# Fused attention and MLP block on one core: order and place of the exactness checks of the MLP's weights, and the first loads and stores split over two queues

## The edit

It has three parts.

1. The pieces are checked in another order, those of wh2 first (`CHECK_ORDER`). Their 16 checks stand at units 8 to 23 of block 5. The other 28 stand at units 8 and 16 of blocks 6 to 19. Six pieces may be under way (`PIECES`). The first late ScalarE exponential waits for the 16 checks of wh2 alone, and block 6 has late units too (`LATE_BLOCKS` from 6).
2. ScalarE's queue issues the constant tables, the first three of which are waited for at the beginning and the other five later. SyncE's queue begins with x. VectorE quantises the first block of x ahead of the weights' statistics, and TensorE transposes it (`BEFORE[0]`) ahead of its set-up products; the transposed signs go through PSUM bank 4 instead of 7.
3. Four of the eight key stores of block 1 go to ScalarE's queue. SyncE's queue loads the first queries before the constants' store, and then, behind a wait for that store, constants and keys of the first quarter; ScalarE's queue does the same for the second quarter.

```diff
-LATE_BLOCKS = range(7, NB_ALL - 1)
+LATE_BLOCKS = range(6, NB_ALL - 1)
...
-CHECK_UNITS = [_u for _u in range(166, 260) if _u % KT not in (0, 1, KT - 1)][:WCHUNKS]
+CHECK_ORDER = sorted(range(WCHUNKS), key=lambda _n: not sum(WPIECES[:2]) <= _n < sum(WPIECES[:3]))
+CHECK_UNITS = [_u for _u in range(168, 190)][:WPIECES[2]] + [KT * _b + _u for _b in range(6, 30) for _u in (8, 16)]
+CHECK_UNITS = CHECK_UNITS[:WCHUNKS]
+PIECES = 6
...
+        def store_keys(eng, g, p):
+            for half in range(2):
+                for u in range(2):
+                    eng.dma_start(KSD[...], khl[:, p, half, ...]).then_inc(k_out[g], 16)
...
-                for p in range(2):
+                for p in range(int(g == 1), 2):
+                    store_keys(sp, g, p)
...
                     if LATE_NUMBER[unit] == 0:
-                        act.wait_ge(weights_checked, WCHUNKS)
+                        act.wait_ge(weights_checked, WPIECES[2])
...
-            piece, ready = weight_piece(True, n)
-            v.wait_ge(wc_in[n % 2], 16 * (n // 2 + 1))
+            piece, ready = weight_piece(True, CHECK_ORDER[n])
+            v.wait_ge(wc_in[n % PIECES], 16 * (n // PIECES + 1))
...
         def _(sp):
-            for dst, src in ((ident, ...), ..., (s12, ...)):
-                sp.dma_start(dst, src).then_inc(consts_in, 16)
+            load_x(sp, 0)
             for k, w in enumerate(("Wqkv", "Wo")):
                 sp.dma_start(W[:, k, :, :], ...).then_inc(weights_in, 16)
-            load_x(sp, 0)
             load_x(sp, 1)
             for v in BEFORE:
                 store_setup(sp, *v)
-                if v == (KM, 0, 1):
-                    for g in range(2):
-                        sp.wait_ge(k_out[g], 128)
-                    for q in range(2):
-                        load_keys(sp, first, q)
+                if v == (KG, 1, 1):
                     sp.wait_ge(q_out[0], 64)
                     sp.wait_ge(qn_out[0], 16)
                     load_queries(sp, first, 0, 0)
+                if v == (KM, 0, 1):
                     sp.wait_ge(consts_out[0], 16)
-                    for q in range(2):
-                        load_consts(sp, first, q)
+                    load_consts(sp, first, 0)
+                    for g in range(2):
+                        sp.wait_ge(k_out[g], 128)
+                    load_keys(sp, first, 0)
...
             for n in range(WCHUNKS):
-                pool.wait_ge(first["probs_free"], IN_RING[CHECK_UNITS[n]] - 3)
-                if n >= 2:
-                    pool.wait_ge(weights_checked, n - 1)
-                pool.dma_start(weight_piece(True, n)[0], ...).then_inc(wc_in[n % 2], 16)
+                pool.wait_ge(first["probs_free"], IN_RING[CHECK_UNITS[n]] - PIECES + 1)
+                if n >= PIECES:
+                    pool.wait_ge(weights_checked, n - PIECES + 1)
+                m = CHECK_ORDER[n]
+                pool.dma_start(weight_piece(True, m)[0], ...).then_inc(wc_in[n % PIECES], 16)
...
         def _(act):
+            for dst, src in ((ident, ...), (gblk, ...), (UTt, ...)):
+                act.dma_start(dst, src).then_inc(consts_in, 16)
+            for dst, src in ((bias, ...), (rotk, ...), (rotq, ...), (s3, ...), (s12, ...)):
+                act.dma_start(dst, src).then_inc(tables_in, 16)
             for v in BEFORE:
                 setup_act(act, *v)
+                if v == (KG, 1, 1):
+                    store_keys(act, 1, 0)
+            act.wait_ge(consts_out[0], 16)
+            load_consts(act, first, 1)
+            for g in range(2):
+                act.wait_ge(k_out[g], 128)
+            load_keys(act, first, 1)
             first_act(act, first)
...
         def _(v):
-            v.wait_ge(consts_in, 16 * 8)
+            v.wait_ge(consts_in, 16 * 3)
             v.tensor_copy(identb[:, :], ident[:, :]).then_inc(dve_set, 1)
+            at_first = Steps(v, dve_s)
+            quantise(v, at_first, 0)
             v.memset(ones[:, :], 1.0).then_inc(dve_set, 1)
...
-            s = Steps(v, dve_s)
-            quantise(v, s, 0)
+            v.wait_ge(tables_in, 16 * 5)
+            s = at_first
             for k in BEFORE:
                 setup_dve(v, s, *k)
```

More of the change, by code:

```diff
@@ L221, in postln_block @@
         MISCB = MISC.bitcast(BF16).rearrange("p (a b) -> p a b", b=P)
+        SGNB = PS[:, 4, :].bitcast(BF16).rearrange("p (a b) -> p a b", b=P)
         W = TD[:, 0:1024].rearrange("p (w c d) -> p w c d", w=2, d=D)
@@ L227, in postln_block @@
         wc16 = [qTb[:, 4 * k:4 * k + 4, :].rearrange("p a b -> p (a b)") for k in range(2)]
-        consts_in, weights_in, x_in = sem("consts_in"), sem("weights_in"), [sem(f"x_in{k}") for k in range(2)]
+        consts_in, tables_in, weights_in, x_in = sem("consts_in"), sem("tables_in"), sem("weights_in"), [sem(f"x_in{k}") for k in range(2)]
         dve_set, pe_set = sem("dve_set"), sem("pe_set")
@@ L242, in postln_block @@
         w_count = {True: [1, 1, 16 * WPIECES[2], 1], False: [16] * 4}
-        wc_in, dve_w, weights_checked = [sem(f"wc_in{k}") for k in range(2)], sem("dve_w"), sem("weights_checked")
+        wc_in, dve_w, weights_checked = [sem(f"wc_in{k}") for k in range(PIECES)], sem("dve_w"), sem("weights_checked")
         stored = sem("stored")
@@ L615, in setup_dve @@
                     rotate_queries(v, s, n)
+        def store_keys(eng, g, p):
+            for half in range(2):
+                for u in range(2):
+                    eng.dma_start(KSD[2 * g + u, (1 - p) * DK:(2 - p) * DK, half * (N // 2):(half + 1) * (N // 2)].rearrange(
+                        "f (c k) -> c f k", c=8), khl[:, p, half, u * 256:(u + 1) * 256].bitcast(F32)).then_inc(k_out[g], 16)
         def store_setup(sp, what, i, g):
@@ L778, in check_dve @@
             v.nop().then_inc(weights_checked, 1)
-            if n + 1 in itertools.accumulate(WPIECES) and ready is not w_in[True][2]:
+            if CHECK_ORDER[n] + 1 in itertools.accumulate(WPIECES) and ready is not w_in[True][2]:
                 v.nop().then_inc(ready, 1)
@@ L1261, in _ @@
         def _(sp):
-            for dst, src in ((ident[:, :], a["ident"]), (gblk[:, :], a["mask"]), (UTt[:, :], a["UT"]),
-                             (rotq[:, :, :, :], a["rotq"]), (rotk[:, :, :], a["rotk"]), (bias[:, :], a["bias"]),
-                             (s3[:, :], a["s3"]), (s12[:, :, :], a["s12"])):
-                sp.dma_start(dst, src).then_inc(consts_in, 16)
+            load_x(sp, 0)
             for k, w in enumerate(("Wqkv", "Wo")):
                 sp.dma_start(W[:, k, :, :], a[w].rearrange("(c p) d -> p c d", p=P)).then_inc(weights_in, 16)
-            load_x(sp, 0)
             load_x(sp, 1)
@@ L1307, in _ @@
             for n in range(WCHUNKS):
-                pool.wait_ge(first["probs_free"], IN_RING[CHECK_UNITS[n]] - 3)
-                if n >= 2:
-                    pool.wait_ge(weights_checked, n - 1)
-                pool.dma_start(weight_piece(True, n)[0], a["mlp"][:, n * QW:(n + 1) * QW]).then_inc(wc_in[n % 2], 16)
+                pool.wait_ge(first["probs_free"], IN_RING[CHECK_UNITS[n]] - PIECES + 1)
+                if n >= PIECES:
+                    pool.wait_ge(weights_checked, n - PIECES + 1)
+                m = CHECK_ORDER[n]
+                pool.dma_start(weight_piece(True, m)[0], a["mlp"][:, m * QW:(m + 1) * QW]).then_inc(wc_in[n % PIECES], 16)
             pool.wait_ge(late_free, len(LATE))
@@ L1324, in _ @@
         def _(pe):
-            pe.wait_ge(consts_in, 16 * 8)
+            pe.wait_ge(consts_in, 16 * 3)
+            pe.wait_ge(dve_set, 1)
+            setup_pe(pe, *BEFORE[0])
             pe.wait_ge(dve_set, 3)
@@ L1340, in _ @@
                     for r in range(DC):
-                        ins = pe.transpose(MISCB[:, k * 4 + c * 2 + r, :], WSG[:, k, r, c * P:(c + 1) * P], identb[:, :])
+                        ins = pe.transpose(SGNB[:, k * 4 + c * 2 + r, :], WSG[:, k, r, c * P:(c + 1) * P], identb[:, :])
             ins.then_inc(pe_set, 1)
             pe.wait_ge(dve_set, 13)
-            for v in BEFORE:
+            for v in BEFORE[1:]:
                 setup_pe(pe, *v)
@@ L1362, in _ @@
         def _(act):
+            for dst, src in ((ident[:, :], a["ident"]), (gblk[:, :], a["mask"]), (UTt[:, :], a["UT"])):
+                act.dma_start(dst, src).then_inc(consts_in, 16)
+            for dst, src in ((bias[:, :], a["bias"]), (rotk[:, :, :], a["rotk"]), (rotq[:, :, :, :], a["rotq"]),
+                             (s3[:, :], a["s3"]), (s12[:, :, :], a["s12"])):
+                act.dma_start(dst, src).then_inc(tables_in, 16)
             for v in BEFORE:
                 setup_act(act, *v)
+                if v == (KG, 1, 1):
[5 more added lines that the diff above has]
+            load_keys(act, first, 1)
             first_act(act, first)
@@ L1411, in _ @@
             v.tensor_copy(sgn[:, :, :, :].rearrange("p w c d -> p (w c d)"),
-                          MISCB[:, 0:8, :].rearrange("p a b -> p (a b)")).then_inc(dve_set, 1)
```

(5 more changed lines are left out.)

## The computation

```
proj = quant4(x) @ ternary(Wqkv).T + b
q = proj as (n, head, dk);  k = v = proj as (head, n, dk)
q, k = rotary(q), rotary(k)
att  = (q @ U) @ (k @ U).T / sqrt(dk)
y    = softmax(att) @ v
x    = layernorm(x + quant4(y) @ ternary(Wo).T)
h    = silu(x @ w1.T * s1) * (x @ w2.T * s2)
h    = gelu(h @ h1.T * s);  h = gelu(h @ h2.T * s)
out  = layernorm(x + h @ w3.T * s3)
```

## Where the time went without the edit

| | us |
|---|---|
| median of 3 runs | 2681.32 (2679.83 to 2683.38) |
| profiled execution, its own time | 2680.78 |
| its span | 2679.0 |
| TensorE busy | 2522.4 (94%) |
| ScalarE busy | 2018.6 (75%) |
| VectorE busy | 1735.6 (65%) |
| mean granted TensorE clock | 0.975 of full |

### One profiled run, no edit

One profiled execution on the slowest core, in us unless ns is written; L12 is line 12 of the kernel. 1 busy time (PEld: TensorE's weight loads), 2 busy tenths in 40 slices (PEclk: granted clock), 3 DMA queues, 4 the chain that ended last, 5 costly groups with the idle time before them and its releaser, 6 DMA issues.

```text
span 2679.0 us, 41386 instructions
## 1 busy us (share of the span) xinstructions
PE 2522.4 (94%) x15898; PEld 1096.6 (41%) x15898; DVE 1735.6 (65%) x2465; ACT 2018.6 (75%) x2234; POOL 32.3 (1%) x64
## 2 busy tenths in 40 slices
PE   3799999489999999999999999999959999999998
PEld 2222222122222222222222222222228888888887
DVE  7354344658777887777887777877425556556563
ACT  1799999489999999999999999999943232222222
POOL 0000001100000000000000000000100000000000
PEclk8899999789999999999999999999979999999999
DMA  2544446553333243332433324333620011110100
GB/s 94 104 105 96 108 116 132 111 85 75 69 71 68 57 76 66 71 68 57 80 62 70 68 61 78 63 68 69 124 50 8 1 24 23 23 23 0 23 8 17
DMA packets 99991, 172.34 MB, mean 64 GB/s; under 512 B 30896, under 2 KB 56528, under 8 KB 99808
## 3 DMA queue, kind: packets, MB, share of 16 engines
q1 hardware_dynamic: 91168, 154.16, 28.3%
q0 software_dynamic: 8640, 15.73, 3.0%
HBM read 144.34 MB, written 25.49 MB: 63 GB/s over the span
## 4 chain that ended last, share of the span: by engine, by line
PE 81%; ACT 5%; issue 5%; DMA 4%; DVE 3%; SPq 1%; ACTq 0%; DVEq 0%; POOLq 0%
PE PS L690 31%; PE PS L660 22%; PE PS L1045 17%; PE PS L1030 5%; ACT PB L738 4%; PE PS L1057 2%; PE PS L675 2%; DMA wh2r<-in_mlp 1%; DMA wh1r<-in_mlp 1%; ACT EXP L738 1%; PE PS L454 1%; PE PS L450 1%; DVE yq L774 1%; DVE same L776 1%; DMA w3r<-in_mlp 0%
## 5 line engine op out<-in xcount | busy, mean ns | idle before, releaser
L738 ACT ACTIVATE PB<-PS 128x1024 f32<-128x1024 f32 x1856 | 1733.7, 1142 | 84.4 <-PE PS L660 81.5
L690 PE MATMUL PS<-PB,V 128*17 128x512 f32 x7424 | 981.1, 600 | 47.7 <-DVE accS L803 46.8
L660 PE MATMUL PS<-QSL,KSL 49*128 49x512 f32 x3904 | 841.1, 470 | 29.2 <-DMA QSL<-QSD 16.0
L660 PEld LDWEIGHTS PS<-QSL,KSL 49*128 49x128 f32 x3904 | 352.5, 184 | 950.7 <-ACT PB L738 855.9
L761 DVE SCALAR_TENSOR_TENSOR EXP<-EXP 128x1024 f32<-128x1024 f32 x288 | 352.8, 1225 | 9.9
L1120 ACT ACTIVATE hfr<-PS,s 128x512 f32<-128x512 f32 x128 | 86.8, 689 | 300.4 <-PE PS L1045 300.3
L690 PEld LDWEIGHTS PS<-PB,V 128*17 128x17 f32 x7424 | 123.2, 95 | 328.4 <-issue 217.9
L1045 PE MATMUL PS<-hidden_ar,wh1r 128*128 128x512 f32 x1024 | 237.5, 391 | 0.0
L749 DVE TENSOR_SCALAR EXP<-PS 128x512 f32<-128x512 f32 x192 | 132.6, 690 | 159.0 <-PE PS L675 156.5
L1045 PE MATMUL PS<-hidden_br,wh2r 128*128 128x512 f32 x1024 | 235.3, 390 | 0.0
L1045 PEld LDWEIGHTS PS<-hidden_br,wh2r 128*128 128x128 f32 x1024 | 191.7, 188 | 39.5
(11 more groups left out here) (149 smaller groups left out, 1458.0 us busy)
## 6 DMA issues: line engine op xcount, KB each, us to landing
KSL<-KSD SPq DMA_DIRECT2D x256, 256.0 KB
KSL<-KSD SPq DMA_DIRECT2D x256, 128.0 KB
QSL<-QSD SPq DMA_DIRECT2D x64, 132.0 KB
KSD<-khl SPq DMA_DIRECT2D x64, 128.0 KB
QSD<-qhl SPq DMA_DIRECT2D x32, 256.0 KB
wh2r<-in_mlp POOLq DMA_DIRECT2D x32, 256.0 KB, 3.1
xg<-in_x SPq DMA_DIRECT2D x8, 512.0 KB, 6.2
QSL<-QSD SPq DMA_DIRECT2D x64, 64.0 KB
```

The source lines that it names most:

```text
L660: ins = pe.matmul(PS[:, 2 * (pair % SLOTS) + e, :], KSL[r, q % 2, s, k * P:(k + 1) * P], QSL[r, b % 2, s, :], start=True, stop=True, tile_ ...
L690: ins = pe.matmul(ACC[i * VW:i * VW + DK + 1, :], V17[:, HT * h + u, c, :], probs[:, (i % 2) * QW:(i % 2 + 1) * QW], start=kt == 0, stop=k ...
L738: act.activation(probs, PS[:, slot:slot + 2, :].rearrange("p a b -> p (a b)"), ACT.Exp).then_inc(at["probs_ready"], 1)
```

## On the chip

New time over old: 0.9867, so faster.

| | before | changed |
|---|---|---|
| median of the runs, us | 2680.57 (4 runs) | 2644.98 (2643.33 to 2646.28, 4 runs) |
| ratio, 95% interval | | 0.9867 (0.985 to 0.9884) |
| profiled execution, span | 2679.0 | 2641.5 |
| mean granted clock | 0.975 | 0.984 |

What follows compares the result with a forecast made beforehand. ScalarE was taken to bound the attention blocks, with TensorE only just ahead in two stretches and two stalls behind VectorE's checks. 52.2 - 14.0 + 4.9 + 1.5 = 44.6 us off gave 2636.7 us; range 2619 to 2647.

Steps and rivals of the forecast that it cites:

- Part 1: Blocks 5 to 7: moving most MLP weight checks out of blocks 5 and 6 removes TensorE's stalls before the transposes; gain 52.2 us.
- Rival C: Block 5: VectorE still late to the transpose, or key loads late behind six pieces; up to 2645.6 us, chance 0.10.
- Part 2: Blocks 6 to 19: 28 checks between VectorE's exponentials delay half-score reads and stall TensorE; 1.0 us per block, 14 us lost.
- the deduction of 0.14 us for TensorE's slack at 1148.51: Blocks 6 to 19, first check: TensorE can give about 0.14 us, so its 0.57 us delay counts as 0.43.
- B: Blocks 6 to 19: all 28 checks are free, swallowed by ScalarE's score store or VectorE's idle time; 2622.7 us, chance 0.22.
- Part 3: The start, up to the first scores: quantising x earlier gains 4.9 us, and reordered stores and loads gain 1.5 us.
- Its first step: Start, VectorE's chain: x block quantised ahead of weight statistics, inputs there by 5.2 us, first product at 20.9; gain 4.9 us.
- Its second step: Start, block 1's stores to first scores: constants stored at 61.9, keys loaded at 67.7, scores at 78.4 against 79.86; gain 1.5 us.
- the sum: Start, key loads: both key quarters arrive together on full engines, 1.57 MB in 8.5 us, before the first scores.
- the reading that the first quarter arrives first: Start, key loads: the first quarter's 0.79 MB arrives before the second's, gaining 4.2 us more; total 2632.5 us.
- Rival D: Blocks 6 to 19: first check waits for its late GpSimd-issued piece, stalling VectorE and TensorE; over 2687 us, chance 0.02.

## Looking back

### Why the prediction came out as it did

**Part 1 was right in mechanism and size.** The checks' stalls ahead of the two transposes were the gain: 52.2 forecast, and with the later checks out of the way 222.1 - 170.3 = 51.8. Block 5's transpose came at 467.2; forecast was 467.9 less what the start gives, and it gave 0.7 at block 4. Block 6 took 56.07 instead of 55.59 with the later checks out of the way, which is the missing half microsecond. The 16 checks ran at 2.02 us a piece but for two pauses for data (1.91 and 0.75 us) and ended at 457.3, forecast 458. Rival C is false, though not idly so: with two under way it comes true, and costs more than its 8.9 us (12.7 at block 5's transpose with five tiles of lead).

**Part 2 was right in mechanism and a little small.** 1.0 us per block forecast, 1.17 measured in most (56.77 against 55.60), so 16.6 us in 14 blocks instead of 14.0; the kernel that moves the checks gives back 16.7. The stands themselves are 0.52 and about 0.61 in most blocks, where I had 0.57 and 0.56: the same sum, 1.13. The term that was wrong is the deduction of 0.14 us for TensorE's slack at 1148.51: the stands pass to the block's time whole. B is false: the checks weren't free where they stood. VectorE's idle time did exist, and the wrong inference in B is that it lies anywhere one likes; it lies ahead of the transpose and between the half reads, and there checks are free.

**Part 3 was wrong in size.** By the traces it is most of the 9 us between 44.6 and 35.6: 6.4 forecast, 0.7 to 0.9 there. By the timed runs of the start alone, 4.2, it is about 2 of them, and then some 4 us stay unexplained, within the interval of the ratio (31 to 40 us off). Its first step, 4.9 us on VectorE's chain, came out as 3.84: the first cast waited until 6.18 for its constants (the last is UTt), 1.0 us later than the 5.2 I took. Its second step, "the store issued at 61.9, key load at 67.7, then 10.7 us", in the old times a gain of 1.5 over 79.86, failed twice. The constants' store went out at 59.88 where the step gives 57.0 (four stores took 3.45 us to issue and four query loads 2.78, beside ScalarE's queue, where I took 2.5 and 1.6), so the key load was at 65.33 instead of 62.8. And from there to the scores it took 13.7 us instead of 10.7. I had reckoned 185 GB/s for 1.57 MB, which is 8.5 us; the packets of the two quarters took 12, about 130 GB/s by the trace, and in three windows of 2 us the engines moved only 109 to 132 GB/s at a share of 1.0 and more. It isn't the x load, whose packets begin when nearly all keys are in, nor the second queue alone: with one queue the same bytes took 11.6 us. Why they moved less wasn't tried. That the two quarters come together, as the sum has it, was right.

**Two rules that were weighed.** The Trainium skill, "DMA: Bandwidth & Descriptors" ("Rules for kernel authors"), says that DMAs of several queues interleave on the same 16 engines. That was weighed against the reading that the first quarter arrives first. The runs side with it: the packets of the two quarters run side by side, and with one queue the scores came 5.5 us sooner after the first quarter's issue. The Trainium skill, "SBUF — State Buffer" ("SBUF: two separate sides"), says that two-port instructions of VectorE keep GpSimd from writing its descriptors. No effect of that on the end showed here: in the changed kernel the pieces of w12, wh1 and w3, issued beside VectorE's exponentials, took 3.0 us to landing in the median. The medians were longer, 4.4 to 6.1 us, in the kernels in which the pieces go out beside a key load: with the check at tile 28 (piece at 1119.52, key load at 1119.66) and with one tile of lead. Rival D came true in the latter, by lateness of issue and that load; no run separates the descriptors from it.

**Sum as measured.** By the traces: 51.8 off, 16.6 back, 0.7 off by block 4's transpose, 0.2 off in blocks 20 to 31, and 1.4 off in the MLP stage. The change doesn't touch that stage, and it lasts 709.6 to 712.0 us in the kernels above, so the 1.4 is no more than it varies by. That is 37.5, by which the profiled executions differ. The medians differ by 35.6: the profiled execution of the changed kernel was the fastest of its four.

### What to carry to other kernels

Idle time on an engine isn't a place for work until one knows what the engine's next instruction releases. Look for the instruction that another engine waits for, here the read of a single PSUM bank, and put filler behind it or at the end of a block. And when a transfer's chain is made shorter, look at what is next on its queue: a wait for a round trip ahead of a load, or a second load that shares the engines, gives the gain back.

### What was not expected

The number of transfers under way and their lead did quite different things. Two under way with one tile of lead cost 124 us against the changed kernel, two with five tiles of lead 15. And a block's time answers to the half-microsecond: 0.52 and 0.61 us of TensorE's stand gave 1.17 us a block, though ScalarE was counted as the bound and TensorE as waiting for it 24 us of 55.
